# Reciprocals of the softmax denominators: VectorE's own operation in place of logarithms and an exponential on ScalarE

### What is the reference?

```python
wei = jnp.einsum('bhqd,bhkd->bhqk', Q, K) * scale
wei = jnp.where(causal, wei, -jnp.inf)
att = jax.nn.softmax(wei, axis=-1)
out = jnp.einsum('bhqk,bhkd->bhqd', att, V)
out = out.transpose(0, 2, 1, 3).reshape(b, t, c)
out = out @ Wo.T + bo
```

### What does the change do?

The three ScalarE operations per pair are gone. VectorE first copies the denominators of a complete pair to the rows of the other half (`spread`, two operations), and then takes their reciprocals in two halves of 256 columns (`recip`), one before and one after the pieces of that group. Two semaphores replace two others; ScalarE's loop keeps only the exponentials of the scores.

```diff
@@ -1090,9 +1091,24 @@
                 v.tensor_copy(OC[:, 0:512], PO2[0]).then_inc(v_oc, 1)
                 v.tensor_copy(OC[:, 512:1024], PO2[1]).then_inc(v_oc, 1)
 
+            def spread(pc):
+
+                v.wait_ge(v_oc, 2 * pc + 2)
+                v.tensor_copy(LD[0:64, :], OC[64:128, 0:512]).then_inc(v_ld, 1)
+                v.tensor_copy(LD[64:128, :], OC[0:64, 512:1024]).then_inc(v_ld, 1)
+
+            def recip(pc, h):
+
+                if h == 0:
+                    v.wait_ge(v_ld, 2 * pc + 2)
+                    if pc > 0:
+                        v.wait_ge(v_nm, 2 * pc)
+                v.reciprocal(RC[:, h * 256:h * 256 + 256], LD[:, h * 256:h * 256 + 256]
+                             ).then_inc(v_rc, 1)
+
             def norm(pc):
                 c, p = pc // 8, pc % 8
-                v.wait_ge(a_r, pc + 1)
+                v.wait_ge(v_rc, 2 * pc + 2)
                 if c >= 2 and p == 0:
                     v.wait_ge(t_e, e_wob(c - 2, 3, 1) + 1)
                 elif c == 1 and p == 0:
@@ -1167,8 +1183,14 @@
                 pc = pair_done(g - 3)
                 if pc is not None:
                     norm(pc)
+                pc = pair_done(g - 2)
+                if pc is not None:
+                    spread(pc)
+                    recip(pc, 0)
                 for m in e_at(g):
                     piece(m)
+                if pc is not None:
+                    recip(pc, 1)
                 pc = pair_done(g - 1)
                 if pc is not None:
                     take(pc)
@@ -1368,26 +1390,9 @@
                                   ps[:].rearrange("p (h q) -> p h q", h=2)[:, :, 0:nq],
                                   AF.Exp, scale=0.125).then_inc(a_exp, 1)
 
-            def recip(pc):
-
-                s_.wait_ge(v_oc, 2 * pc + 2)
-                if pc > 0:
-                    s_.wait_ge(a_r, pc)
-                s_.activation(LD[0:64, :], OC[64:128, 0:512], AF.Ln).then_inc(a_nl, 1)
-                s_.activation(LD[64:128, :], OC[0:64, 512:1024], AF.Ln).then_inc(a_nl, 1)
-                s_.wait_ge(a_nl, 2 * pc + 2)
-                if pc > 0:
-                    s_.wait_ge(v_nm, 2 * pc)
-                s_.activation(RC, LD, AF.Exp, scale=-1.0).then_inc(a_r, 1)
-
             s_.wait_ge(v_p, 32 * NP)
-            for g in range(NU // 2 + 2):
-                if g < NU // 2:
-                    exps(2 * g)
-                    exps(2 * g + 1)
-                pc = pair_done(g - 2)
-                if pc is not None:
-                    recip(pc)
+            for n in range(NU):
+                exps(n)
 
     return nc
 
```

More of the change, by code:

```diff
@@ L266, in build_program @@
         v_e, v_bs, v_mv, v_oc, v_nm = sem("v_e"), sem("v_bs"), sem("v_mv"), sem("v_oc"), sem("v_nm")
+        v_ld, v_rc = sem("v_ld"), sem("v_rc")
         a_rot, a_rab, a_wk, a_sg = sem("a_rot"), sem("a_rab"), sem("a_wk"), sem("a_sg")
@@ L269, in build_program @@
         a_sq, a_tr, a_q, a_k = sem("a_sq"), sem("a_tr"), sem("a_q"), sem("a_k")
-        a_exp, a_nl, a_r = sem("a_exp"), sem("a_nl"), sem("a_r")
+        a_exp = sem("a_exp")
         t_kr, t_v, t_tr = sem("t_kr"), sem("t_v"), sem("t_tr")
```

### Where does the old version spend its time?

The page is one execution under the profiler, slowest core; times in us unless marked ns, Lnnn a source line. Parts: engine busy times, 40 slices in busy tenths (PEclk is TensorE's granted clock), DMA queues, the critical chain, the costliest instruction groups (busy, mean ns, idle before and its releaser), DMA issues.

```text
span 1059.1 us, 14559 instructions; the slowest of 8 cores (1036.4 to 1059.1 us)
## 1 busy us (share of the span) xinstructions
PE 840.8 (79%) x4096; PEld 353.5 (33%) x4096; DVE 624.8 (59%) x1002; ACT 599.3 (57%) x833; POOL 192.5 (18%) x345
## 2 busy tenths in 40 slices
PE   1644567775999989988868899998788888888876
PEld 1211233332443433434323344333333333333323
DVE  6799687874688865788607964464324422342253
ACT  3597553445464464644224666767767777777710
POOL 3003010102010020210004421161312113430010
PEclk9886688898887777998989999999999999999999
DMA  9949435477353749444789324320211021001001
GB/s 223 206 64 201 103 110 80 157 231 140 93 181 108 215 145 156 122 125 150 199 218 296 98 80 145 101 90 6 90 57 39 11 80 50 31 1 41 22 19 80
DMA packets 43006, 120.81 MB, mean 114 GB/s; under 512 B 3504, under 2 KB 22960, under 8 KB 39728
## 3 DMA queue, kind: packets, MB, share of 16 engines
q1 hardware_dynamic: 32528, 105.19, 32.0%
q0 software_dynamic: 10400, 14.68, 10.0%
HBM read 97.32 MB, written 39.32 MB: 129 GB/s over the span
## 4 chain that ended last, share of the span: by engine, by line
PE 51%; issue 14%; ACT 13%; DVE 13%; DMA 6%; POOL 1%; SPq 1%; ACTq 0%; DVEq 0%; POOLq 0%
PE PTR L625 14%; PE PKV L618 9%; PE PJB L813 6%; ACT XNS L1365 5%; PE PJB L625 4%; PE PJA L625 4%; DMA q_s<-R 4%; DVE R L914 3%; PE PTR L618 3%; PE PJA L618 3%; PE PKV L790 3%; PE PJA L790 2%; PE PTR L633 2%; ACT XNS L1367 2%; PE PJB L618 2%
## 5 line engine op out<-in xcount | busy, mean ns | idle before, releaser
L618 PE MATMUL PKV<-R 128*128 128x512 bf16 x512 | 151.0, 460 | 40.6 <-DVE R L892 23.8
L1365 ACT ACTIVATE XNS<-PKV 128x1024 bf16<-128x1024 f32 x128 | 130.9, 1023 | 89.5 <-PE PKV L790 89.4
L813 PE MATMUL PJB<-XNS,R 128*128 128x512 bf16 (+3 forms) x640 | 144.8, 349 | 4.1 <-DVE X L1091 3.4
L633 PE MATMUL PTR<-IDENTB,LNB 128*128 128x128 bf16 x512 | 45.9, 250 | 87.1 <-DVE LNB L972 66.4
L625 PE MATMUL PTR<-RING,XNS 128*128 128x512 bf16 x384 | 96.7, 399 | 10.4 <-DVE XNS L1123 10.3
L588 POOL TENSOR_SCALAR_AFFINE_SELECT XNS<-XNS 128x256 bf16<-128x256 bf16 x128 | 54.5, 435 | 251.7 <-ACT XNS L1365 223.1
L618 PEld LDWEIGHTS PKV<-R 128*128 128x128 bf16 x512 | 57.2, 114 | 125.9 <-issue 102.8
L1365 ACT ACTIVATE XNS<-PJA 128x1024 bf16<-128x1024 f32 x96 | 98.6, 1027 | 0.0
L813 PEld LDWEIGHTS PJB<-XNS,R 128*128 128x128 bf16 x640 | 56.5, 98 | 80.2 <-issue 32.2
L790 PE MATMUL PKV<-R 64*128 64x512 bf16 (+1 forms) x320 | 59.3, 364 | 24.1 <-ACT XNS L1365 19.3
L790 PE MATMUL PJA<-R 64*128 64x512 bf16 (+2 forms) x320 | 54.9, 336 | 28.9 <-ACT XNS L1365 21.9
(11 more groups left out here) (126 smaller groups left out, 1423.8 us busy)
## 6 DMA issues: line engine op xcount, KB each, us to landing
X<-x SPq DMA_DIRECT2D x16, 512.0 KB, 11.4
RING<-wsg_s SPq DMA_DIRECT2D x4, 2048.0 KB, 12.0
x_s<-X SPq DMA_DIRECT2D x12, 512.0 KB, 4.2
RING<-woa_s SPq DMA_DIRECT2D x3, 2048.0 KB, 12.4
RING<-wvb_s SPq DMA_DIRECT2D x3, 2048.0 KB, 10.0
RING<-wq_s SPq DMA_DIRECT2D x3, 2048.0 KB, 10.8
RING<-wkb_s SPq DMA_DIRECT2D x3, 2048.0 KB, 11.4
RING<-x_s SPq DMA_DIRECT2D x12, 512.0 KB, 3.5
```

The source lines that it names most:

```text
L618: ins = t_.matmul(out, w[:, i * 1024 + c0:i * 1024 + c0 + 128], src[:, i * 512:i * 512 + 512], start=(i == 0), stop=(i == 7))
L633: ins = t_.transpose(ob[:, i * 128:i * 128 + 128], LNB[:, (t % 2) * 1024 + i * 128:(t % 2) * 1024 + i * 128 + 128], IDENTB[:])
L813: ins = t_.matmul(PO2[h][:, q0:512], VS[kt // 4][:, va + h * 64:va + h * 64 + 128], pb[:, h * 512:h * 512 + nq], start=(i == 0), stop=(i = ...
L1365: s_.activation(pb, ps[:], AF.Exp, scale=0.125).then_inc(a_exp, 1)
```

### What were the times without the change?

| | before |
|---|---|
| time, median of 2 runs | 1060.25 us (1057.86 to 1062.63) |
| the profiled execution's own time; span of its slowest core | 1060.65 us; 1059.1 us |
| TensorE busy | 840.8 us (79%) |
| VectorE busy | 624.8 us (59%) |
| ScalarE busy | 599.3 us (57%) |
| the two logarithms and the exponential, median of one each | 628, 628 and 630 ns |
| cores' spans | 1036.4 to 1059.1 us |

### What was predicted before the run?

The prediction took VectorE to bound the first stage of the second attention, with gaps left in later stages. 1060 us plus 37 (first stage), 4 (second), 2 (later) and 3 (last pair) gave 1106 us, range 1080 to 1122 us.

### Did it help?

Change in run time: +3.2%.

The changed kernel takes 1094.76 us (median of 11 runs) against 1060.07 us (10 runs of the kernel before on the same chip): 1.0316 times, 95% interval 1.026 to 1.0372, so about 34 us more.

The account below looks back on a forecast made before the run.

Parts of the forecast that it names:

- That VectorE bounds the first chunk, and ScalarE's relief cannot pay there: First stage of the second attention: VectorE busy 41.69 of 46 us, hardly pausing in a pair's 7.19 us; ScalarE's operations hidden.
- The price of a pair: VectorE's added time per pair of heads: two copies of about 0.5 us, reciprocals counted with 4.2 us, about 5.2 us together.
- The first chunk: First stage of the second attention: eight pairs at 5.2 us, 42 us, less 4.3 us of VectorE's idle time, +37 us.
- The later chunks and the last pair: After the first stage: +4 us in the second, +2 us in later stages, +3 us at the last pair.
- the second chunk: Second stage: 5.2 us per pair into 5.7 us of scattered VectorE gaps delays some evacuations of the projections, +4 us.
- The last pair: End of the second attention: everything waits; ScalarE's three operations and hand-overs, 2.3 us, become 5.2 us, +3 us.
- The rival: Reciprocal near the scan's rate: a pair gains only 2.3 us, first stage 14 us, ending near 1075 us; within 2%: 0.15.
- the estimate of 5.4 us per pair: Reciprocals of a pair on VectorE as eight passes at the copy's 0.67 us for 512 columns; sum about 1115 us.

### Why was the prediction right, and which of its terms were off?

The main cause of the loss is VectorE's own time in the first of the four query chunks. There this engine was already the limit, and the new work, 4.61 us per pair of heads, goes into the span whole: from the take of one pair's results out of PSUM to the next it is 11.80 us instead of 7.19 us, and the eight pairs of the chunk take 36 us more (97.87 us instead of 61.70 us on comparable cores), beside 34 us measured for the whole kernel. With VectorE's reciprocals in that chunk alone the kernel took 1.033 times as long as before, the full loss; with them in the three other chunks alone 1.0004 times. With half of the columns of each reciprocal left out a pair fell by 1.60 us, what the two reciprocals became shorter; with the reciprocals moved behind the other work of their group it stayed at 11.76 us.

Point by point:

- That VectorE bounds the first chunk, and ScalarE's relief cannot pay there: right. Before, its operations stood back to back for 7.19 us per pair, and it was busy 41.69 of 46 us. It was so with little to spare: on two of the eight cores, where TensorE's granted clock in that chunk was 0.81 of full speed, a pair took 7.80 us, and VectorE waited twice for TensorE in it, 0.16 and 0.39 us.
- The price of a pair, forecast as 5.2 us: 4.61 us. The reciprocals were counted with 4.2 us, a choice out of two to four times the scan's 1.27 us that nothing in the trace narrowed, and took 3.5 us (two of 1.75 us); the copies were counted with 0.5 us each and took 0.42 us.
- The first chunk, forecast as 37 us (eight pairs less 4.3 us in which the engine had been idle): 36 us. That it came so close is luck, two errors that cancel: the price was 0.6 us too high, 4.7 us over eight pairs, and of the 4.3 us of idle time hardly any was given back (eight times 4.61 us are 36.9 us). The engine was 91% busy before and 93% after; in the pair of 11.80 us after, no gap between its operations waits for another engine.
- The later chunks and the last pair, forecast as 9 us more: nothing in sum, and this is the step that failed. The prediction held that ScalarE's three operations of 0.63 us lie hidden except where the normalisation waits for them. In the third chunk they did not: they stood ahead of an exponential of scores, TensorE waited 1.25 us for it instead of 0.67 us, and in the pairs where the granted clock was 0.90 instead of 1.00 its next eight products, of 128 x 512 each, took up to 3.6 us instead of 1.90 us. On the cores compared four of five pairs there became shorter, by up to 2.3 us and 7.2 us in all, of which about 0.6 us a pair are ScalarE's and the rest the clock; on other cores, with fewer pairs at the lower clock before, it was less. The kernel with the new way in the later chunks alone shows the same 76.3 us for this part, and the kernel with the old way there 80.0 to 81.8 us.
- In the second chunk the loss was larger than the 4 us forecast, 7.8 us on the cores compared, and 6.2 us of it came at one pair and by a way that the prediction did not have: the later multiplications of that pair came to lie beside two additions of GpSimd (below).
- The last pair, forecast as 3 us more, became 2.3 us longer up to the multiplication (4.61 us instead of 2.31 us); from the take before it to the end it was 66.8 to 68.7 us before and 68.6 to 68.9 us after on six of the eight cores, so less than that stayed in the time.
- The rival, a reciprocal near the rate of the scan, 1.27 us for 512 columns, and a time near 1075 us: the reciprocal took 3.5 us for 512.

So the forecast of 1106 us lay 11 us above the measured 1095 us, nearly all of it the 9 us for the later chunks.

The Trainium skill, "VectorE: DVE Perf Modes", section "First, the fixed hardware budget", gives the reciprocal as an iterative divide with a repeat count of 8; the estimate of 5.4 us per pair that the prediction worked out from it with eight passes at the rate of a copy out of PSUM was too high by half. The trace has 0.95 us for 128 columns and 1.75 us for 256, so 6.25 ns for each further column; the two reciprocals of a pair are 5.2 times a copy of 512 columns in 0.67 us, not eight times.

### What carries over to other kernels?

Before work is moved from one engine to another, look at the engine that takes it over stage by stage: VectorE was busy for 59% of the whole span, but for 91% of a stretch of 46 us in one chunk, and that chunk alone made the loss. Price the operation by its columns: 3.5 us of reciprocals replaced 1.9 us of logarithms and an exponential. And look at what stands behind the work that is taken away: three short operations of ScalarE, 1.9 us together, in front of an exponential cost about 0.6 us a pair in one chunk, and 2.3 us where the clock fell too. What the third chunk gave back the second lost, so a division by stages (the old way in the chunk where VectorE is full, the new one elsewhere) came out level with the kernel before here, not ahead of it.

### What was not expected of the hardware?

- VectorE's reciprocal in f32 took 0.95 us for 128 columns and 1.75 us for 256: 0.15 us and 6.25 ns per column.
- Two multiplications of VectorE on SBUF operands, 1.4 to 1.5 us together on that core where no addition of GpSimd ran beside them, lasted 4.99 us beside two additions of GpSimd of 5.09 us, and ended 0.56 us after these. The Trainium skill, "SBUF — State Buffer", section "Who interferes with whom", says that a VectorE instruction with two SBUF inputs contends with a GpSimd instruction that reads SBUF; the trace agrees, with 4.99 us against 1.40 us. It is no matter of the changed kernel alone: before, one pair's multiplications took 4.93 us beside two such additions. At the pair that lost 6.2 us, with the reciprocals behind the other work the multiplications began 2.4 us after the additions and took 3.56 us, and the pair lost 4.7 us; with half of the columns left out they took 3.44 us, and it lost 2.4 us. In the last chunk the changed kernel has multiplications of 4.99 us too, in a pair that takes 22.2 us as before. No run here took the additions away, so how much of the 6.2 us is theirs is read from timelines alone.
- TensorE's clock does not set the pace of the first chunk after the change: its pairs took the same 11.81 us on a core with a granted clock of 0.76 in that stretch as on one with 0.64. In the third chunk before, eight products behind a wait of TensorE of 1.25 us took 3.49 us instead of 1.90 us, about what the lower of its two levels (1.2 instead of 2.4 GHz) would make of them; on the same kernel the same wait stood in pairs whose granted clock stayed at 1.00. What decides between the two no run here shows.
